# One attention-and-experts layer on eight cores: first quad of heads in two pairs, keys used from PSUM, float32 scores on row halves, masks of two quads by TensorE

## The chip, the cores and the metric
The program runs on the 8 cores of one Trainium2 chip. Each core takes one of eight sequences (256 tokens, width 128) with all the weights, and no core waits for another. The time is device microseconds of the slowest core.

## What is computed
The layer is attention A, a mixture of experts, attention B, and the experts again, each added to `x`. The change lies in attention A alone:

```python
kv = x @ Wkv;  k, v = kv[..., :64], kv[..., 64:]
q = layer_norm(x, gamma) @ Wq                      # 16 heads of 64
k = concat([null_k (2 rows), k]);  v = concat([null_v (2 rows), v])
q = l2norm(q) * q_scale;  k = l2norm(k) * k_scale  # one set of keys for all heads
sim = (q @ k.T) * 8.0                              # 256 queries, 258 keys
sim = where(masked, -max, sim)                     # causal; the first 64 tokens see each other
out = softmax(sim) @ v;  out = out(all heads) @ Wout
```

## The kernel before
Heads go in 8 pairs (`c`) and 4 quads (`g`) of two pairs. Tokens and keys are turned to two blocks of 128 and a rest: a "wide" job scores the first 128 keys against the first 254 queries (`MAIN`) for both heads (`s`) of a pair, a "late" job the second 128 keys against queries 126 to 253 for a quad, and one "ends" job takes the last 2 queries of all heads. `JOBS` lists the 13 jobs in the order in which they are scored, exponentiated and masked. Every engine has its instructions written out in order, and semaphores join them.

- The front: VectorE makes the statistics, TensorE turns the centred tokens, ScalarE writes `xgT`, TensorE projects the queries by quads (`project_queries`) and keys with values (`project_keys`). ScalarE squares, VectorE sums and floors (`query_sums`, `query_squares`), GpSimd raises to the power -0.5 (`query_norms`, `key_norms`, `key_rstds`), VectorE scales from PSUM to `qn` and `kn`. Between them TensorE runs `spin` products on idle data.
- `transpose_queries(g)`: ScalarE (`query_rounded`) and VectorE (`query_rests`) split each transposed head into a rounded part and a rest, stacked on 128 partitions in `q2`; the keys are split in the same way into `k_hi` and `k_lo`. So `sims(j)` is two passes of 128 rows in float32r, one by `k_hi`, one by `k_lo`.
- `exps(j)` on ScalarE, `mask(j)` on GpSimd (select, to zero), then `weigh(g)` on TensorE: probabilities by `vals`, 48 instructions on column halves. `heads_normed`, `transpose_heads`, `heads_take` and `project_out` follow.
- The order on TensorE is sims 0, turn 1, weigh 0, sims 1, turn 2 and 3, weigh 1, sims 2, heads 0, sims 3 and ends, heads 1, weigh 2, and so on. Before them stands, in order, the wait for the transfer `late`, whose `gate` part one small product needs.

```python
transpose_queries(0)
transpose_keys()
project_queries(3)
spin(SPINS_SIMS, ring[1])
...
sims_of(0)
transpose_queries(1)
weigh(0)
```

## Time and profile before

| | us |
|---|---|
| time, median of 3 runs (lowest, highest) | 71.26 (71.11, 73.59) |
| time of the profiled execution | 71.64 |
| its span (core 2; the cores have 68.3 to 69.6) | 69.6 |
| TensorE busy | 60.3 (87%) |
| VectorE busy | 45.0 (65%) |
| ScalarE busy | 32.2 (46%) |
| GpSimd busy | 25.3 (36%) |

The span runs from the first to the last instruction of the slowest core; the profiled time is 2.0 us more than it. PE is TensorE's products, PEld its weight loads, DVE VectorE, ACT ScalarE, POOL GpSimd, SP SyncE; L876 is the helper that issues nearly all products, so a row is told by its tiles. A float32 product appears as two instructions.

### The profile page before, as it was taken

How to read it: one execution, taken by the hardware profiler on the slowest of the kernel's cores; microseconds unless marked ns; L12 is line 12 of the kernel's file. 1: busy time of each engine (PE TensorE's matmuls, PEld its weight loads, DVE VectorE, ACT ScalarE, POOL GpSimd, SP SyncE). 2: the span in 40 equal slices, each digit the busy share in tenths (PEclk: the TensorE clock that was granted, in tenths of full speed). 3: DMA queues.
4: the chain of work that ended last, by engine and by line, in shares of the span. 5: the costliest groups of instructions: out<-in, count | busy, mean ns of one | idle time of the engine just before them, and what ended most of it. 6: DMA issues, size and time to landing. Idle time of an engine off the chain costs nothing.

```text
span 69.6 us, 1582 instructions; the slowest of 8 cores (68.3 to 69.6 us)
## 1 busy us (share of the span) xinstructions
PE 60.3 (87%) x580; PEld 47.6 (68%) x580; DVE 45.0 (65%) x151; ACT 32.2 (46%) x79; POOL 25.3 (36%) x55
## 2 busy tenths in 40 slices
PE   3999999396896979999999989999959999999720
PEld 2567988282685867898899856877937865777410
DVE  0256395739749589748754676999563448879930
ACT  0442319175882997977000035297202462457800
POOL 5300486993495721992000066400040000629200
PEclk9999999999999999999999999999999999999999
DMA  0866288999701444300000000000000000000002
GB/s 0 141 129 223 13 210 176 229 158 161 146 21 49 98 86 99 92 1 0 0 9 0 0 0 9 0 0 0 9 0 0 0 0 0 0 0 0 0 0 75
DMA packets 3671, 3.71 MB, mean 53 GB/s; under 512 B 464, under 2 KB 3280, under 8 KB 3664
## 3 DMA queue, kind: packets, MB, share of 16 engines
q1 hardware_dynamic: 2944, 2.37, 14.4%
q0 software_dynamic: 144, 0.85, 7.6%
q10 hardware_dynamic: 576, 0.40, 3.3%
q8 instruction: 4, 0.07, 0.4%
q14 instruction: 3, 0.02, 0.1%
HBM read 4.34 MB, written 0.13 MB: 64 GB/s over the span
## 4 chain that ended last, share of the span: by engine, by line
PE 56%; DMA 16%; DVE 8%; ACT 7%; issue 4%; POOL 2%; SPq 2%; DVEq 0%; ACTq 0%
PE ring L876 24%; PE two L876 14%; DMA late<-in_late 9%; DMA wq<-in_wq 7%; PE yb L876 4%; ACT hq L868 3%; PE ring L1131 3%; PE tr L876 3%; PE tr L994 2%; DVE q L506 2%; PE tr L918 1%; SPq L270 1%; POOL rstd L302 1%; DVE hv L721 1%; ACT p L786 1%
## 5 line engine op out<-in xcount | busy, mean ns | idle before, releaser
L302 POOL TENSOR_TENSOR rstd<-ve,neghalf 128x2 f32<-128x2 f32 x3 | 2.1, 705 | 22.9 <-DVE ve L406 22.9
L876 PE MATMUL ring<-idle 128*128 128x256 bf16 x56 | 9.4, 311 | 1.1 <-DVE idle L421 1.1
L876 PEld LDWEIGHTS ring<-idle 128*128 128x128 bf16 x56 | 5.9, 110 | 3.0 <-DVE idle L421 1.1
L316 POOL TENSOR_TENSOR rn<-ss,neghalf 128x8 f32<-128x8 f32 x4 | 6.6, 1647 | 1.0 <-DVE ss L493 1.0
L876 PE MATMUL two<-vals,p 128*64 128x65 f32 x192 | 6.7, 224 | 0.2 <-POOL p L327 0.2
L327 POOL TENSOR_SCALAR_AFFINE_SELECT p<-p 128x128 f32<-128x128 f32 (+1 forms) x16 | 4.3, 295 | 6.3 <-ACT p L786 6.1
L876 PEld LDWEIGHTS two<-vals,p 128*64 128x64 f32 x192 | 6.0, 138 | 0.9 <-issue 0.7
L876 PE MATMUL ring<-q,k_hi 128*128 128x508 f32 (+3 forms) x14 | 5.3, 382 | 1.5 <-issue 1.0
L786 ACT ACTIVATE p<-ring,shift 128x508 f32<-128x508 f32 x8 | 5.1, 684 | 3.1 <-PE ring L876 3.1
L876 PE MATMUL ring<-q,k_lo 128*128 128x508 f32 (+3 forms) x14 | 4.9, 371 | 0.1
L876 PE MATMUL ring<-wout,oT 128*128 128x128 f32 x32 | 4.3, 281 | 0.0
L506 DVE TENSOR_TENSOR q<-tr,q 64x512 fp32r<-64x512 f32 x4 | 2.8, 689 | 2.2 <-ACT q L775 2.2
L876 PEld LDWEIGHTS ring<-q,k_hi 128*128 128x128 f32 (+1 forms) x14 | 2.5, 180 | 2.3 <-issue 1.2
L876 PEld LDWEIGHTS ring<-wout,oT 128*128 128x128 f32 x32 | 3.8, 191 | 0.2
L876 PE MATMUL tr<-idle 128*128 128x256 bf16 x26 | 3.8, 272 | 0.0
L817 ACT ACTIVATE xT<-ring 128x256 f32<-128x256 f32 x1 | 0.4, 384 | 7.3 <-PE ring L1100 7.3
L506 DVE TENSOR_TENSOR q<-yb,q 64x512 fp32r<-64x512 f32 x4 | 2.8, 689 | 1.3 <-ACT q L775 1.2
L775 ACT CAST q<-tr 64x512 fp32r<-64x512 f32 x4 | 2.3, 580 | 1.9 <-PE tr L918 1.9
L526 DVE COPY oT<-tr 128x508 f32<-128x508 f32 x3 | 2.1, 685 | 1.7 <-PE tr L994 1.7
L520 DVE TENSOR_TENSOR on<-two,rd 128x256 f32<-128x256 f32 x8 | 3.0, 420 | 0.1
L484 DVE TENSOR_REDUCE ss<-qsq 128x8 f32<-128x512 f32 x3 | 2.0, 682 | 1.6 <-ACT qsq L768 1.6
L876 PEld LDWEIGHTS ring<-q,k_lo 128*128 128x128 f32 (+1 forms) x14 | 2.5, 181 | 0.8 <-DVE k_lo L512 0.5
(236 smaller groups left out, 150.9 us busy)
## 6 DMA issues: line engine op xcount, KB each, us to landing
half<-in_half POOLq DMA_DIRECT2D x1, 832.0 KB, 12.6
wout<-in_wout SPq DMA_DIRECT2D x1, 512.0 KB, 7.2
wdn_wide<-in_half SPq DMA_DIRECT2D x8, 64.0 KB, 2.3
late<-in_late SPq DMA_DIRECT2D x1, 396.0 KB, 6.3
wq<-in_wq SPq DMA_DIRECT2D x3, 128.0 KB, 4.7
wdn_wide<-in_half SPq DMA_DIRECT2D x8, 24.0 KB, 2.4
kvw<-in_kvw ACTq DMA_DIRECT2D x1, 129.5 KB, 4.9
wq<-in_wq ACTq DMA_DIRECT2D x1, 128.0 KB, 5.1
```

The costliest lines, as they stand in the source:

```text
L302: nc.gpsimd.tensor_tensor(rstd[:], ve[:], neghalf[:, 0:TILES], ALU.pow).then_inc(s_rstd, 1)
L316: nc.gpsimd.tensor_tensor(rn[:, g].rearrange("p t h -> p (t h)"), ss[:, g, 1].rearrange("p t h -> p (t h)"), neghalf[:], ALU.pow).then_inc ...
L327: last = nc.gpsimd.affine_select(out=part, in_=part, compare_op=ALU.is_ge, fill=0.0, base=base, pattern=[[0, 2], [step, n]], channel_multi ...
L484: nc.vector.tensor_reduce(ss[:, g, 0].rearrange("p t h -> p (t h)"), qsq[:, g].rearrange("p (h d) -> p h d", d=DH), AX.X, ALU.add).then_in ...
L506: last = tt(q2[other, 2 * g:2 * g + 2, s, :], src[own], q2[own, 2 * g:2 * g + 2, s, :].bitcast(F32), ALU.subtract)
L520: last = tt(on[:, g, t], heads_out[:, t, :, 0:DH], rd[:, g, t].unsqueeze(2).to_broadcast([P, 4, DH]), ALU.mult)
L526: nc.vector.tensor_copy(oT[:, 2 * g:2 * g + 2, 0:MAIN], tr[:, 0:2 * MAIN].rearrange("p (j q) -> p j q", j=2)).then_inc(s_oT, 1)
L775: nc.scalar.copy(q2[own, 2 * g:2 * g + 2, s, :], src[own]).then_inc(s_q_hi, 1)
L786: activate(p0[:, job[1]], src[:, 0:2 * MAIN].rearrange("p (s q) -> p s q", s=2), ACT.Exp, bias=shift[:]).then_inc(s_exp, 1)
L868: activate(hq[:, BLOCK_UNITS[u][0]:BLOCK_UNITS[u][-1] + 1, :], hv[:, BLOCK_UNITS[u][0]:BLOCK_UNITS[u][-1] + 1, :], ACT.Square).then_inc(s_ ...
L876: return nc.tensor.matmul(out_, lhsT, rhs, start=start, stop=stop, skip_group_check=True)
L1131: last = nc.tensor.transpose((ring[k] if e != 1 else ring[3])[:, at:at + P], gate_w[:, t, e:e + 1].to_broadcast([P, P]), ident)
```

## The change
- Quad 0 is projected, squared, summed, scaled and turned as two pairs, each with its own copy to `qT`, one by ScalarE and one by VectorE. Quad 1 is squared and summed in two halves.
- Keys and values stay in PSUM: the null keys come in by one more product (`ident` by `nullpad`), the squares of the keys move to ScalarE, `kn` and `vals` are made from the bank. `kn` goes in two steps, and block 0 is turned and copied first.
- No split in parts: `qT` and `kT` are plain float32, and a score job is a product on partitions 0 to 63 for the first head and one on 64 to 127 for the second, each into its own bank of a pair of banks. There are two such pairs, used in turn by all jobs. The last two queries are copied to `q_ends`, with zeros in the other half.
- Masks of quads 0 and 1: before the scores TensorE writes -1e30 with a bf16 identity by a mask tile; the scores are added to it. The tiles are made by GpSimd at the start. GpSimd goes on masking quads 2, 3 and the ends.
- Order: the wait for `late` comes after the first scores; quad 1 is turned and quad 3 projected inside weigh(0), quad 2 turned inside weigh(1), quad 3 turned after the late scores of quad 2. The transfer `half` is issued by GpSimd after quad 1's power. The spins between projections go from 4 + 8 + 5 to 4, those ahead of them from 6 to 2, the 4 ahead of the scores go. `wup_mixed` is made after `ends_take`.

```diff
@@ -64,16 +65,16 @@
 
 JOBS = [("wide", 0), ("wide", 1), ("late", 0), ("wide", 2), ("wide", 3), ("late", 1),
         ("wide", 4), ("wide", 5), ("late", 2), ("wide", 6), ("wide", 7), ("late", 3), ("ends",)]
-JOB_BANKS = [1, 0, 4, 1, 0, 2, 3, 1, 0, 2, 3, 1, 0]
 RING = 4
-SUMMED_BY_ACT = 1
+MASKED_BY_PE = 2
+POOL_MASKS = [job for job in JOBS if job[0] == "ends" or job[1] // (2 if job[0] == "wide" else 1) >= MASKED_BY_PE]
 LONG_FIRST = (1, 0)
 
 
 
 SPINS_START, SPINS_X, SPINS_HOP, SPINS_NORM, SPINS_EXP = 10, 3, 3, 3, 5
-SPINS_STATS, SPINS_CENTRE, SPINS_TURNED, SPINS_APART = 2, 3, 6, (4, 8, 5)
-SPINS_SIMS, SPINS_LATE = 4, 14
+SPINS_STATS, SPINS_CENTRE, SPINS_TURNED, SPINS_APART = 2, 3, 2, 4
+SPINS_LATE = 14
 
...
-        ends_out = yb[0:HEADS * ENDS, 0:VW]
+        ends_out = tr[0:HEADS * ENDS, 0:VW]
 
         b_sims = [ring[3][:, 0:P], yb[:, 0:SEQ]]
         b_queries = [tr[:, 0:P], ring[0][:, 0:P]]
-        job_banks = ring + [tr]
         y_banks = [(ring[2][:, 0:P], ring[3][:, 0:P])] + [(tr[:, 0:P], yb[:, 0:P])] * 3
-        unit_banks = [two[:, 0], two[:, 1], ring[3][:], ring[2][:], ring[1][:], ring[0][:]]
+        unit_banks = [two[:, 0], two[:, 1], ring[3], ring[2], ring[1], ring[0]]
         shared_banks = [ring[1][:, 0:SEQ], ring[0][:, 0:SEQ]]
-        q_banks = [two[:, 0], two[:, 1], ring[2][:], ring[3][:]]
+        q_banks = [None, tr[:], yb[:], tr[:]]
+        pair_banks = [two[:, c, 0:2 * P] for c in range(2)]
+        pair_turned_banks = [ring[1][:, 0:2 * P], two[:, 0, 0:2 * P]]
+        turned_banks = [None, ring[2], yb, tr]
...
@@ -296,6 +310,16 @@
             nc.gpsimd.memset(vals[:, :, DH:], 1.0).then_inc(s_consts, 1)
             nc.gpsimd.memset(ones[:], 1.0).then_inc(s_consts, 1)
             nc.gpsimd.memset(biased[:, :, EXPERTS:], LARGEST).then_inc(s_consts, 1)
+            nc.gpsimd.memset(q_ends[:], 0.0).then_inc(s_consts, 1)
+            for tile in (identb, wide_mask, late_mask):
+                nc.gpsimd.memset(tile[:], 0.0).then_inc(s_mask_made, 1)
+            pool.wait_ge(s_mask_made, 3)
+            nc.gpsimd.affine_select(out=identb[:], in_=identb[:], compare_op=ALU.not_equal, fill=1.0, base=0,
+                                    pattern=[[-1, P]], channel_multiplier=1).then_inc(s_mask_made, 1)
+            for part, base, step, n in ((wide_mask[:, 0:PREFIX], PREFIX + NULLS - 1, 0, PREFIX),
+                                        (wide_mask[:, PREFIX:], PREFIX + NULLS, 1, KEYS0 - PREFIX), (late_mask[:], 0, 1, P)):
+                nc.gpsimd.affine_select(out=part, in_=part, compare_op=ALU.is_ge, fill=MASKED, base=base,
+                                        pattern=[[step, n]], channel_multiplier=-1).then_inc(s_mask_made, 1)
 
...
+            query_norms(1)
             pool.dma_start(half[:], half_in).then_inc(s_ld_half, 16)
-            query_norms(0)
-            key_norms()
-            query_norms(1)
-            key_rstds()
             query_norms(2)
-            for j in range(3):
-                mask(j)
             query_norms(3)
-            for j in range(3, len(JOBS)):
-                mask(j)
+            for job in POOL_MASKS:
...
             ts(shift[:], bound_max[:, 1:2], 0.0, None, ALU.min).then_inc(s_shift, 1)
-
-            def key_vars():
-
...
-                return g + 1 if g < SUMMED_BY_ACT else g
+                k = got_kv[:, a:b, 0:DH].unsqueeze(2).to_broadcast([P, b - a, 2, DH])
+                r = krn[:, a:b].unsqueeze(2).unsqueeze(3).to_broadcast([P, b - a, 2, DH])
+                tt(kn[:, a:b], k, r, ALU.mult).then_inc(s_kn, 1)
+
+            def pair_sums(c):
+                dve.wait_ge(s_pair_sq, c + 1)
...
-            query_squares(0)
-            keys()
-            queries_scaled(0)
+                                          ring[1][0:DH, h * n:h * n + n].rearrange("p (c q) -> p c q", q=ENDS)).then_inc(s_oT_ends, 1)
+
+            pair_sums(0)
+            key_sums()
+            pair_sums(1)
+            pair_scaled(0)
...
+            half_sums(0)
+            keys_scaled(0, 1)
+            keys_scaled(1, BLOCKS)
+            half_sums(1)
             query_squares(1)
+            pair_scaled(1)
+            values()
+            dve.wait_ge(s_pair_turned[1], 1)
+            nc.vector.tensor_copy(qT[:, 1, :], pair_turned_banks[1]).then_inc(s_pair_qT[1], 1)
+            dve.wait_ge(s_gate_sums_psum, 1)
+            ts(gate_sums[:], two[:, 1, 0:EXPERTS], 0.5, None, ALU.mult).then_inc(s_gate_sums, 1)
+            queries_scaled(1)
             query_sums(2)
-            keys_scaled()
             query_squares(2)
-            query_rests(0)
-            key_rests()
-            queries_scaled(1)
-            values()
-            dve.wait_ge(s_gate_sums_psum, 1)
-            ts(gate_sums[:], yb[:, 0:EXPERTS], 0.5, None, ALU.mult).then_inc(s_gate_sums, 1)
+            heads_normed(0)
+            queries_scaled(2)
             query_sums(3)
             query_squares(3)
-            query_rests(1)
-            queries_scaled(2)
+            heads_normed(1)
             queries_scaled(3)
-            heads_normed(0)
-            query_rests(2)
-            query_rests(3)
-
             dve.wait_ge(s_ld_late, 16)
             ts(ebias_half[:].rearrange("p t e -> p (t e)"), lt("ebias"), 0.5, None, ALU.add).then_inc(s_ebias, 1)
-            heads_normed(1)
             heads_take(0)
             heads_take(1)
+            heads_normed(2)
+            ends_normed()
+            heads_take(2)
+            ends_take()
             dve.wait_ge(s_ld_half, 16)
             for a, b, src in ((0, MAIN_CHUNKS, wup), (MAIN_CHUNKS, CHUNKS, wup_rest)):
                 nc.vector.tensor_copy(wup_mixed[:, a:b, :].rearrange("p j (e r) -> p j e r", r=GRAN),
                                       src.rearrange("p e (j r) -> p j e r", r=GRAN)[:, 0:b - a]).then_inc(s_up_mixed, 1)
-            heads_normed(2)
-            ends_normed()
-            heads_take(2)
-            ends_take()
             heads_normed(3)
             last_heads_take()
...
-                        for h in range(4):
-                            at = slice(t * QCOLS + h * DH, t * QCOLS + h * DH + DH)
-                            last = activate(qsq[:, g, at], q_banks[g][:, at], ACT.Square, accum_out=ss[:, g, 0, t, h:h + 1])
...
-            for g in range(QUADS - 1):
-                query_square(g)
-            query_rounded(0)
-            key_rounded()
-            query_square(QUADS - 1)
+            pair_square(0)
+            key_square()
+            pair_square(1)
+            half_squares()
+            act.wait_ge(s_pair_turned[0], 1)
+            nc.scalar.copy(qT[:, 0, :], pair_turned_banks[0]).then_inc(s_pair_qT[0], 1)
+            keys_turned(0, 1, kT_first)
+            keys_turned(1, BLOCKS, kT_rest)
             act.wait_ge(s_shift, 1)
-            for j in range(3):
-                exps(j)
-            query_rounded(1)
-            for j in range(3, 6):
-                exps(j)
-            query_rounded(2)
-            query_rounded(3)
-            for j in range(6, len(JOBS)):
+            exps(0)
+            query_square(2)
+            exps(1)
+            exps(2)
+            queries_turned(1)
+            query_square(3)
+            exps(3)
+            exps(4)
+            exps(5)
+            queries_turned(2)
+            exps(6)
+            exps(7)
+            exps(8)
+            queries_turned(3)
+            act.wait_ge(s_pair_qT[1], 1)
+            act.wait_ge(s_qT, QUADS - 1)
+            act.wait_ge(s_consts, 6)
+            for s in range(2):
+                rows = slice(s * DH, s * DH + DH)
+                nc.scalar.copy(q_ends[rows, s], qT[rows, :, MAIN:]).then_inc(s_q_ends, 1)
...
@@ -881,12 +916,19 @@
                     mm(dst[:, 0:SEQ], idle[:, 0:P], idle[:])
 
 
+            def project_pair(c):
+                pe.wait_ge(s_xgT, 1)
+                pe.wait_ge(s_ld_wq[0], 16)
+                for t in range(TILES):
+                    last = mm(pair_banks[c][:, t * P:(t + 1) * P], xgT[:, t * P:(t + 1) * P], wq[:, c * P:(c + 1) * P])
+                last.then_inc(s_pair_psum, 1)
+
             def project_queries(g):
-                if g == 0:
-                    pe.wait_ge(s_xgT, 1)
                 pe.wait_ge(s_ld_wq[g], 16)
-                if g == 1:
-                    pe.wait_ge(s_xaT, 1)
+                if g == 2:
+                    pe.wait_ge(s_kT, 2)
...
                 pe.wait_ge(s_ld_kvw, 16)
                 pe.wait_ge(s_xaT, 1)
+                mm(kv_bank[:, 0:P], ident, field(kvw, KVW_AT, "nullpad"), True, False)
                 for b in range(BLOCKS):
-                    last = mm(ring[1][:, b * P:(b + 1) * P], xaT[:, b * P:(b + 1) * P], field(kvw, KVW_AT, "wkv"))
+                    last = mm(kv_bank[:, b * P:(b + 1) * P], xaT[:, b * P:(b + 1) * P], field(kvw, KVW_AT, "wkv"), False, True)
                 last.then_inc(s_kv_psum, 1)
 
-            def transpose_keys():
-                pe.wait_ge(s_kn, 1)
-                for b in range(BLOCKS):
...
+                if a:
+                    pe.wait_ge(s_key_var, 1)
+                for k in range(a, b):
+                    last = nc.tensor.transpose(dst[:, (k - a) * P:(k - a + 1) * P], kn[:, k].rearrange("p a d -> p (a d)"), ident)
                 last.then_inc(s_kT_psum, 1)
 
+            def transpose_pair(c):
+                pe.wait_ge(s_pair_qn, c + 1)
+                for t in range(TILES):
+                    last = nc.tensor.transpose(pair_turned_banks[c][:, t * P:(t + 1) * P], qn[:, 0, t, c * P:(c + 1) * P], ident)
+                last.then_inc(s_pair_turned[c], 1)
...
+                    pe.wait_ge(s_exp, 2)
                 for j in range(2):
                     for t in range(TILES):
                         at = j * SEQ + t * P
-                        last = nc.tensor.transpose((tr, yb)[g % 2][:, at:at + P], qn[:, g, t, j * P:(j + 1) * P], ident)
+                        last = nc.tensor.transpose(turned_banks[g][:, at:at + P], qn[:, g, t, j * P:(j + 1) * P], ident)
                 last.then_inc(s_qT_psum, 1)
 
-            both_parts = ((k_hi, s_k_hi), (k_lo, s_k_lo))
+            def masks(j):
+                job, dst = JOBS[j], score_banks[j % 2]
+                pe.wait_ge(s_mask_made, 7)
+                if j >= 2:
+                    pe.wait_ge(s_exp, j - 1)
+                if j == 0:
+                    pe.wait_ge(s_pair_qT[0], 1)
+                elif j == 1:
+                    pe.wait_ge(s_kT, 1)
...
+                elif j == 3:
+                    pe.wait_ge(s_qT, 1)
+                for s in range(2):
+                    if job[0] == "wide":
+                        mm(dst[:, s, 0:KEYS0], identb[:], wide_mask[:], True, False)
+                    else:
+                        mm(dst[:, s, 0:2 * P], identb[:], late_mask[:].unsqueeze(1).to_broadcast([P, 2, P]), True, False)
 
             def sims(j):
-                job, dst = JOBS[j], job_banks[JOB_BANKS[j]]
-                before = [i for i in range(j) if JOB_BANKS[i] == JOB_BANKS[j]]
-                if before:
...
-                elif JOB_BANKS[j] in (2, 3):
-                    pe.wait_ge(s_qn, JOB_BANKS[j] + 1)
-                if job[0] == "wide":
-                    pe.wait_ge(s_q_lo, job[1] // 2 + 1)
...
+                    g = job[1] if job[0] == "late" else job[1] // 2
+                    if g == 0:
+                        for c in (0, 1) if job[0] == "late" else (job[1],):
+                            pe.wait_ge(s_pair_qT[c], 1)
+                    else:
+                        pe.wait_ge(s_qT, g)
+                    for s in range(2):
+                        rows = slice(s * DH, s * DH + DH)
+                        if job[0] == "wide":
+                            last = mm(dst[:, s, 0:MAIN], kT[rows, 0, :], qT[rows, job[1], 0:MAIN], masked, True)
+                        else:
+                            last = mm(dst[:, s, 0:2 * P], kT[rows, 1, :], qT[rows, 2 * job[1]:2 * job[1] + 2, KEYS0:MAIN], masked, True)
                 last.then_inc(s_sim, 1)
 
             def head_at(c, s):
...
+                def ready(job):
+                    if job in POOL_MASKS:
+                        pe.wait_ge(s_mask, POOL_MASKS.index(job) + 1)
+                    else:
+                        pe.wait_ge(s_exp, JOBS.index(job) + 1)
+
                 if g == 0:
                     pe.wait_ge(s_values, 1)
-                    pe.wait_ge(s_qn, 2)
+                    pe.wait_ge(s_gate_sums, 1)
                 else:
                     pe.wait_ge(s_on, g)
                 for c in (2 * g, 2 * g + 1):
                     if c == 2 * g + 1:
                         between()
-                    pe.wait_ge(s_mask, JOBS.index(("wide", c)) + 1)
+                    ready(("wide", c))
...
                 for c in (2 * g, 2 * g + 1):
                     for s in range(2):
                         last = halves(1, c, s, p1[:, c, s, :], vals[:, 1], False, True)
                 last.then_inc(s_pv, 1)
...
+            moved = shift_ident
+            mm(yb[:, 0:2], moved[:, 0:P], mv[:, :, 1], True, False)
+            mm(yb[:, 1:3], moved[:, P:], mv[:, :, 1], False, True).then_inc(s_var_psum, 1)
+            project_pair(0)
             project_keys()
-            moved = shift_ident
-            mm(yb[:, 0:1], moved[:, 0:P], mv[:, 0, 1:2])
-            mm(yb[:, 1:2], moved[:, P:], mv[:, 0, 1:2], True, False)
-            mm(yb[:, 1:2], moved[:, 0:P], mv[:, 1, 1:2], False, True)
-            mm(yb[:, 2:3], moved[:, P:], mv[:, 1, 1:2]).then_inc(s_var_psum, 1)
-            spin(SPINS_APART[0], tr)
+            project_pair(1)
             project_queries(1)
...
+                sims(JOBS.index(("wide", 2 * g)))
+                sims(JOBS.index(("wide", 2 * g + 1)))
+
+            def late_sims(g):
+                sims(JOBS.index(("late", g)))
+
+            sims(0)
             project_queries(2)
-            spin(SPINS_APART[2], tr)
+            transpose_pair(1)
             pe.wait_ge(s_ld_late, 16)
             pe.wait_ge(s_consts, 4)
-            pe.wait_ge(s_key_var, 1)
-            mm(yb[:, 0:EXPERTS], ones[:], lt("gate")).then_inc(s_gate_sums_psum, 1)
-            transpose_queries(0)
-            transpose_keys()
...
-                        sims(j)
-
-            sims_of(0)
-            transpose_queries(1)
-            weigh(0)
-            sims_of(1)
-            transpose_queries(2)
+            mm(two[:, 1, 0:EXPERTS], ones[:], lt("gate")).then_inc(s_gate_sums_psum, 1)
+            masks(1)
+            sims(1)
+            masks(2)
+            sims(2)
+
+            def turn_second():
+                transpose_queries(1)
+                project_queries(3)
+
+            weigh(0, between=turn_second)
+            masks(3)
+            sims(3)
+            masks(4)
+            sims(4)
+            masks(5)
+            sims(5)
+            weigh(1, between=lambda: transpose_queries(2))
+            wides(2)
+            transpose_heads(0)
+            late_sims(2)
             transpose_queries(3)
-            weigh(1)
...
-            transpose_heads(0)
-            sims_of(3)
+            transpose_heads(1)
+            wides(3)
+            late_sims(3)
             sims(JOBS.index(("ends",)))
-            transpose_heads(1)
             weigh(2)
```

## Rows read from the trace of the kernel before

**Rows 1.** The page: busy time of the engines, and the chain by engine
```profile
PE 60.3 (87%) x580; PEld 47.6 (68%) x580; DVE 45.0 (65%) x151; ACT 32.2 (46%) x79; POOL 25.3 (36%) x55
...
PE 56%; DMA 16%; DVE 8%; ACT 7%; issue 4%; POOL 2%; SPq 2%; DVEq 0%; ACTq 0%
```

**Rows 2.** The chain in order of time: start us, us, what
```profile
7.11 6.29 DMA late<-in_late
...
13.44 0.39 PE yb L876 x2
...
17.66 0.70 ACT p L786
...
18.42 0.57 POOL p L327 x2
...
19.12 1.82 PE two L876 x48
20.94 0.54 issue
...
30.45 1.55 PE two L876 x48
...
48.07 0.11 PE yb L876 x2
```

**Rows 3.** Groups of instructions: busy us, mean ns, then idle before
```profile
L316 POOL TENSOR_TENSOR rn<-ss,neghalf 128x8 f32<-128x8 f32 x4 | 6.6, 1647 | 1.0 <-DVE ss L493 1.0
...
L786 ACT ACTIVATE p<-ring,shift 128x508 f32<-128x508 f32 x8 | 5.1, 684 | 3.1 <-PE ring L876 3.1
...
L484 DVE TENSOR_REDUCE ss<-qsq 128x8 f32<-128x512 f32 x3 | 2.0, 682 | 1.6 <-ACT qsq L768 1.6
...
L308 POOL TENSOR_TENSOR krn<-kss,neghalf 128x3 f32<-128x3 f32 x1 | 0.9, 855 | 0.2 <-DVE kss L465 0.2
```

**Rows 4.** Timeline, 6 to 10 us: start, us, engine line op
```profile
5.88 0.42 DVE L435 COPY xaT<-ring 128x256 f32<-128x256 f32 x1
...
6.95 0.85 PEld L876 LDWEIGHTS ring<-kvw,xaT 128*128 128x128 f32 x6
...
9.07 1.03 PE L876 MATMUL two<-wq,xgT 128*128 128x256 f32 x4
...
9.84 0.35 DVE L461 TENSOR_REDUCE kss<-ksq 128x3 f32<-128x192 f32 x1
```

**Rows 5.** Timeline of TensorE: score jobs, and the last output products
```profile
26.34 0.39 PE L876 MATMUL ring<-q,k_lo 128*128 128x508 f32 x1
...
26.58 0.39 PE L876 MATMUL ring<-q,k_hi 128*128 128x508 f32 x1
...
37.26 1.95 PE L876 MATMUL ring<-wout,oT 128*128 128x128 f32 x16
```

**Rows 6.** Timeline of TensorE around weigh(2), the last transpose in a narrow window
```profile
29.81 0.64 PE L994 MATMUL tr<-shift_ident,on 126*128 126x126 f32 x4
...
30.17 0.27 PE L994 MATMUL tr<-shift_ident,on 128*128 128x128 f32 x1
...
30.38 1.62 PE L876 MATMUL two<-vals,p 128*64 128x65 f32 x48
...
31.93 0.64 PE L876 MATMUL yb<-vals,p_ends 128*32 128x65 f32 x6
```

**Rows 7.** Transfer of `half`, its first reader, then the timeline to 40 us
```profile
half<-in_half POOLq DMA_DIRECT2D x1, 832.0 KB, 12.6
...
L579 DVE COPY wup_mixed<-half x2: 346/382/417, 31.1 to 31.4; 128x1024 bf16<-128x1024 bf16 x1, 128x384 bf16<-128x384 bf16 x1
...
31.32 1.37 ACT L813 CAST wdn_mixed<-wdn_wide 128x1408 bf16<-128x1408 f32 x1 [0.49 <-DMA wdn_wide<-in_half]
...
35.50 0.21 DVE L517 RECIPROCAL rd<-two 128x8 f32<-128x8 f32 x1 [0.75 <-PE two L876]
...
40.03 0.38 ACT L817 ACTIVATE xT<-ring 128x256 f32<-128x256 f32 x1 [7.35 <-PE ring L1100]
```

**Rows 8.** Busy time of each engine in 10 to 15 us, granted clock last but two
```profile
10.00:15.00 5.00, 3.95 (x30) 3.31 (x29) 2.65 (x10) 2.95 (x19) 4.33 (x5) 1.00 1.03 202
```

252 lines of the change are left out of this document (127 added, 125 removed).

## The prediction

> **What bounds the kernel now.** I read the page's busy line and chain first [rows 1]. TensorE is busy for 87% of the span and the chain runs through it for 56%; no other engine is near. The chain in order of time [rows 2] shows three regions. Up to 17.6 us it follows transfers and the making of the first scores: the second link is `late`, landing at 13.40, and TensorE stands before the `gate` product for it although `wq` has long landed. The first exponential starts at 17.66 and the first weighing by values at 19.12. From 21.5 on it is nearly one line of TensorE work; the longest stop in it is the 0.54 us before 21.48. After the attention the two kernels do the same, so I need one anchor: the start of weigh(2), 30.38 [rows 6]. What moves it moves the end.
>
> **How I price TensorE work.** A float32 product is two instructions. Four of them with 256 moving columns take 1.03 us [rows 4], the last one's own 0.38 off and divided by three: 0.21 each. A 128-column one costs 0.11 (16 `wout` instructions in 1.95 less 0.28) [rows 5]. A bf16 one of 128 columns costs 0.055: a pair in 0.11 [rows 2]. A score job of quads now is one pass with `k_hi` and one with `k_lo`, starting 0.24 apart [rows 5]: 0.46 us. A result is there 0.17 us after the last slot.
>
> **Part 1, the scores.** A job becomes two float32 products on 64 rows each. The nearest rows are the weighings, on 64 columns: 48 instructions of 65 columns in 1.62 less 0.22, 0.030 each [rows 6], where the 0.21 for 256 columns makes 0.054 for 65. So two halves of the array work together there. If row halves do the same, a job is two slots of 0.21: 0.43 us, as now. If not, 0.85. I take 0.43, since a column half is the nearest case, and keep the other as a rival. Part 3 of the Trainium skill's "TensorE: Matmul & The Clock Gate" says that products on different row groups run concurrently; no run yet shows it. By it the sum stays at two slots.
>
> A change between full array and half array costs time. The last full transpose starts at 30.17, the first half-array product at 30.38: 0.21 where 0.11 to 0.12 is the pace (a transpose is one instruction: four take 0.64, the last 0.27 of it) [rows 6]. The way back, from weighing to the 32-column products, is 0.15 where the pace in pairs is 0.06: the last weighing ends at 32.00 and takes 0.22, so starts at 31.78, and the next is at 31.93. The first slot of the new shape is also longer than later ones (0.11 against 0.06). I take 0.15 a change; bounds are 0.05 and 0.20. Before, only weighings change shape. Now each group of score jobs does too: with masks between them, jobs 0 to 5 are six visits, jobs 6 and 7 one, job 8 one, 9 to 11 one, and weigh(0) and weigh(1) are now opened up for transposes. By Part 4's list some 13 of these are new and on the path before weigh(2): 2.0 us (0.7 to 2.6). The Trainium skill's "TensorEngine Tiling (Array Packing)", Tiling Modes, says that changing the mode drains TensorE. That rule speaks against this change, and the gap in the rows agrees with it in kind.
>
> **Part 2, masks by TensorE.** Wide: two bf16 products, 0.11. Late: two of 256 columns, 0.22. Over quads 0 and 1 that is 0.9 us on TensorE, and removes the wait of weigh(0) and weigh(1) on GpSimd: there the mask of a wide job takes 0.57 in the chain [rows 2], and afterwards GpSimd is off that path. Making the masks costs GpSimd four memsets and four selects near 0.3 us each (two select in that 0.57), from 2.4 to about 4.5; its next work comes at 7.3, so the price is nothing. If later, masks(0) would wait.
>
> **Part 3, the start.** Step by step [rows 3, 4]. `xgT` is ready at about 6.15 as before. Pair 0 is projected by 6.9 (four slots of 0.11), squared on ScalarE (0.38 for 256 columns [rows 7]) by 7.33, summed on VectorE (0.42 for 256, between 0.35 for 192 and 0.68 for 512) and floored (0.16) by 8.0. The powers on GpSimd take 0.86 and 1.65 for 3 and 8 columns, so 1.0 for 4. Its order is key_rstd, pair 0, keys, pair 1, quad 1: starting at 7.27 (`kvw` had landed when the key products began at 6.95; two small steps on VectorE follow), they end at 8.1, 9.2, 10.05, 11.1, 12.8. VectorE is the longer one here: key sum and floor to 9.2, pair 1's to 9.87, pair 0 scaled to 10.32, half of quad 1 summed to 10.77, key block 0 scaled (0.28) to 11.08, the others (0.42) to 11.52, then the second half, the floor, pair 1 scaled to 12.57, values to 12.95. The keys' second transpose is out at 11.95, ScalarE's copy (0.4 to 0.5) at 12.45. The first scores start at 12.05, the first exponential at 12.7: 5.0 us ahead of 17.66. project_queries(2) waits for that key copy and for a shape change, 12.63 to 13.48; pair 1's transposes are out at 13.86, VectorE's copy (0.42) at 14.3, so sims(1) starts at 14.35. The gate product and masks(1) hide in that wait. `late` is now waited for at 13.7; it landed at 13.40 beside `half`, which now goes later, so it is no longer on the path.
>
> What is queued behind the moved issue of `half` (GpSimd, 0.77 us, now after quad 1's power): only quad 2's power, whose sum is not ready before 15. It goes out at 12.8 instead of 7.70. Even with its old 12.6 us to landing it arrives near 26 instead of 20.3, and SyncE's 16 issues of `wdn_wide` that wait for it end 5.5 us later; ScalarE's cast of `wdn_wide`, now at 31.32 for 1.37 us, ends by 38.3 while ScalarE is next needed at 40.03 [rows 7]. Hidden, with 1.7 us to spare. `wup_mixed` on VectorE moves behind ends_take: 0.76 us, into a gap of 0.75 before heads_normed(3) [rows 7]. Hidden, just; if not, some 0.1 us.
>
> **Part 4, from sims(1) to weigh(2).** sims(1) 0.43, change 0.15, late mask 0.22, change 0.15, sims(2) 0.43, change, weighing of pair 0 0.47, change, transposes of quad 1 0.45, projection of quad 3 0.85, change, rest of weigh(0) 0.93: 18.88. Change, mask 0.11, change, sims(3) 0.43: 19.72. The same for sims(4): 20.56. There are only two score banks, so masks(5) waits for exponential 3, which runs 19.94 to 20.62 (0.68 each [rows 3]): then 0.22 + 0.15 + 0.43 to 21.47. Weigh(1) with quad 2's transposes inside: four terms of work 0.47 + 0.45 + 0.93 and three changes: 23.77. sims(6), (7) and two changes with transpose_heads(0): 25.37; sims(8) waits for exponential 6 (25.25): 25.95. Quad 3's transposes to 26.55, transpose_heads(1) waits for VectorE's copy (0.69), to 27.1. ScalarE: exponentials 7, 8 to 26.86, copy of quad 3 (0.6) to 27.5, two small copies to 28.0. sims(9) 27.55, sims(11) behind exponential 9 at 28.9, the ends behind exponential 10 at 29.55 to 30.3, a change, weigh(2) at 30.45. Before: 30.38. So an opening 5.0 us earlier is given back: 1.9 by the projections of quads 2 and 3 and pair 1's transposes, which lay ahead of the first exponential, 0.7 by masks (masks(1) is hidden), 2.0 by changes of shape, and the remaining 0.5 by waits for copies and for two banks, less the stops that go. Net +0.07 us. The profiled execution took 71.64 (span 69.6), the median of the runs shown is 71.26, 0.38 lower; the forecast is 71.7 on the first, **71.3** on the second.
>
> **The rivals.**
> *A, the chain is shorter.* A change of shape may cost 0.05 instead of 0.15, since a queued weight load may hide it: 13 x 0.1 = 1.3 us, and the waits behind exponentials 9 and 10 in Part 4 may shrink by 0.7. 71.3 - 1.3 - 0.7 = 69.3. For it: the gap from transposes to weighings is only 0.1 over pace, and GpSimd's masks leave the first two weighings. Against: the slot after the gap is long too.
> *B, row halves don't run together.* The score jobs of 0.43 become 0.85; ten stand on the path: 71.3 + 4.2 = 75.5. It decides if the second half's product starts over 0.2 us after the first. For it: no row of before has a row half. Against: the pairs in the weighings.
> *C, the clock falls.* TensorE stood at granted 1.00 throughout, also from 10 to 15 us where it was busy 3.95 of 5 us [rows 8], with 17 idle-data products as filler between projections that are now four. From 9.3 to 14.3 my schedule has it working about 3 of 5 us. If the grant goes from the upper level, 2.4 GHz, to the lower, 1.2, in that stretch or behind it, each microsecond of TensorE work costs another: 2 us gives 73.3. It decides if the granted clock shows under 1.0 in 10 to 20 us.
> *D, the change doesn't start early.* If VectorE's and GpSimd's queue of small steps costs 0.1 us more at ten hand-overs, 72.3; inside the forecast's own range.
>
> **How the numbers follow.** Forecast 50%, 71.3, own range 70.0 to 72.6 (D above; a change at 0.10 below). A 24%, B 10%, C 16%. The range takes A to its middle and C to its upper part and leaves out B: 69.0 to 73.9. A measurement of this kernel can tell about 2%, 1.4 us, from no change: faster than 69.8 is most of A and a little of the forecast, 25%; slower than 72.7 is B, most of C and a little of the forecast, 25%; between, 50%.
>
> **What would show it.** First exponential near 12.7 and sims(1) near 14.35 (Part 3); a score job's four products in two slots of 0.21, not four (Part 1, B); 0.1 to 0.2 us of "issue" idle at each change of shape (A); weigh(2) near 30.4; granted clock 1.00 (C); `late` and the `wdn_wide` cast off the chain. The forecast is wrong if weigh(2) starts over 1.4 us away from 30.4, or if something after the attention moves by itself.

## The result and the profile after

The changed kernel takes 73.30 us, the median of 4 runs (73.11 to 73.47); the kernel before 71.59, the median of 4 on the same chip (71.11 to 73.59). The ratio is 1.026, 95% interval 1.017 to 1.035. Comparisons here leave out executions with a disturbed die or over 1.5% above the fastest of their kernel; where a kernel has a late core (below) only at times, that leaves those executions out too, so counts of late cores and the median of all runs stand beside the ratios.

The forecast was 71.3, the range 69.0 to 73.9. The time lies in the range, but above 72.7, where the prediction put 25%; the likeliest case ("within 2%", 50%) did not come about, though the interval of the ratio begins just under 2%. The first view to read says where the 2 us are: the spans by core.

```profile
core 0: 69.0 us, clock 1.000
...
core 2: 69.4 us, clock 1.000
...
core 6: 71.7 us, clock 1.000
core 7: 69.6 us, clock 1.000
```

Seven cores have 69.0 to 69.6 us; before, all eight had 68.3 to 69.6. One core has 71.7, and the slowest core is the time. In the four runs 1, 2, 1 and 4 of the 8 cores had 71.2 to 71.7, not always the same ones. So two questions: why is a core late by 2.1 us, and what did the other cores do.

Time and span are not the same, and the difference matters below. The profiled execution takes 73.47 us with a span of 71.7, so 1.8 us lie outside the span of its slowest core; before it was 71.64 and 69.6, so 2.0. Over all executions of all versions of the changed kernel this rest is 1.7 to 1.9 us; over those of the kernel before and its versions it is 2.0 to 3.5, mostly 2.1. So some 0.35 us of every comparison between new and old lie outside all that a trace shows, in favour of the new one. The prediction had no term for it, and no run tells what part of the change brings it.

The page, busy shares and chain, answers [rows 1]. The chain of this core is followed back only to 29.45 us, which is why its shares come to 55%; on it, from there to the end, VectorE and ScalarE have 5% each and no transfer stands:

```profile
PE 63.5 (89%) x597; PEld 48.3 (67%) x597; DVE 39.7 (55%) x146; ACT 30.7 (43%) x66; POOL 23.4 (33%) x54
...
PE 42%; ACT 5%; DVE 5%; issue 2%; POOL 1%; DVEq 0%
```

**The late core.** The timeline of core 6 (start, us, engine, line, operation): the four instructions of pair 0, six of the keys, four of pair 1, four of quad 1, the first scores, then the copy and the scores of pair 1:

```profile
6.97 1.20 PE L911 MATMUL two<-wq,xgT 128*128 128x128 f32 x4
...
8.39 1.49 PE L911 MATMUL scores<-kvw,xaT 128*128 128x128 f32 x6
9.67 1.06 PE L911 MATMUL two<-wq,xgT 128*128 128x128 f32 x4
10.53 1.08 PE L911 MATMUL tr<-wq,xgT 128*128 128x256 f32 x4
...
13.54 0.70 PE L911 MATMUL scores<-qT,kT 64*128 64x254 f32 x4
...
15.55 0.42 DVE L576 COPY qT<-two 128x256 f32<-128x256 f32 x1 [1.42 <-PE two L955]
...
16.12 0.70 PE L911 MATMUL scores<-qT,kT 64*128 64x254 f32 x4 [0.36 <-DVE qT L576]
```

And the same instructions on core 2:

```profile
6.22 0.71 PE L911 MATMUL two<-wq,xgT 128*128 128x128 f32 x4 [0.56 <-ACT xgT L772]
...
6.99 0.83 PE L911 MATMUL scores<-kvw,xaT 128*128 128x128 f32 x6
7.66 0.61 PE L911 MATMUL two<-wq,xgT 128*128 128x128 f32 x4
8.11 1.03 PE L911 MATMUL tr<-wq,xgT 128*128 128x256 f32 x4
...
11.10 0.70 PE L911 MATMUL scores<-qT,kT 64*128 64x254 f32 x4
```

And the busy times of core 6 from 8 to 10 us, the granted clock last but two:

```profile
8.00:10.00 2.00, 2.00 (x11) 2.00 (x11) 0.58 (x2) 0.47 (x2) 1.12 (x2) 1.00 0.57 154
```

The same four products of pair 0 take 1.20 and 0.71 us, the same six key products 1.49 and 0.83. From the start of the six to the start of what follows it is 1.28 us (8.39 to 9.67) and 0.67 (6.99 to 7.66), so 0.21 and 0.11 a slot: half pace against full. From 10.53 on the two agree: the four products of quad 1, 256 columns each, take 1.08 and 1.03. The first scores of core 6 start at 13.54, those of core 2 at 11.10, and nothing behind them makes up the 2.4 us. Of these 0.75 had arisen before pair 0 (6.97 against 6.22), 1.7 arise between pair 0 and the first scores (6.57 us against 4.88). The granted clock of core 6 is given as 1.00 where it runs at half pace, so in this stretch the pace of equal products is the evidence and that column is not. On every core of both kernels the first idle-data products run at that pace and TensorE steps up at some point; on core 2 it had done so before 6.22, on core 6 after 9.9. I call a core on which the first projections still run at half pace a late core.

A late landing of the tokens is an obvious other cause: on core 6 TensorE stands 0.46 us for them. But on core 7 it stands longer, and its projections run at full pace:

```profile
4.00 1.28 PE L911 MATMUL scores<-idle 128*128 128x256 bf16 x5 [0.57 <-DMA x_sb<-in_x]
...
6.62 0.71 PE L911 MATMUL two<-wq,xgT 128*128 128x128 f32 x4 [0.26 <-ACT xgT L772]
```

**The front, and the shape of the array.** First core 6 in a window that ends 0.06 us after the first row-half product has started: two instructions had started by then (the second 7 ns behind), and both together took 0.48 us; the whole job, four instructions, took 0.70. Then the same core from 20 us: two wide jobs of quad 1, sims(3) and sims(4), with the weight load of the mask between them, weigh(2), and four later instructions of other engines:

```profile
13.54 0.48 PE L911 MATMUL scores<-qT,kT 64*128 64x254 f32 x2
```

```profile
21.08 0.70 PE L911 MATMUL scores<-qT,kT 64*128 64x254 f32 x4
...
21.71 0.11 PEld L911 LDWEIGHTS scores<-wide_mask,identb 128*128 128x128 bf16 x2 [0.33 <-issue]
...
21.93 0.70 PE L911 MATMUL scores<-qT,kT 64*128 64x254 f32 x4
...
32.45 1.62 PE L911 MATMUL two<-vals,p 128*64 128x65 f32 x48
...
33.81 1.36 ACT L848 CAST wdn_mixed<-wdn_wide 128x1408 bf16<-128x1408 f32 x1 [0.77 <-DMA wdn_wide<-in_half]
...
37.57 0.21 DVE L532 RECIPROCAL rd<-two 128x8 f32<-128x8 f32 x1
...
42.10 0.38 ACT L852 ACTIVATE xT<-scores 128x256 f32<-128x256 f32 x1 [6.93 <-PE scores L1182]
```

Row halves do run together (rival B is out). A wide job with its mask takes 0.84 or 0.85 us from start to start, 21.08 to 21.93: two slots of 0.21 are 0.43, a change back to the full array takes 0.20 (the next starts 0.63 after the first, 21.71), the mask 0.11, the change to halves 0.10. The two changes make 0.30 together, the forecast 0.15 each. The way back takes 0.20 between products of one data type too: the first scores start at 11.10 on core 2, the projection of quad 2 at 11.73. [rows 6] shows such a gap before the change, there between transposes on the full array and weighings on 64 columns.

**What lies behind.** On core 6 `half` lands 8.8 us after its issue instead of 12.6 [rows 7]. The cast starts at 33.81 instead of 31.32 and ends 6.9 us ahead of ScalarE's next use at 42.10. The reciprocal of the last quad starts at 37.57 with no gap ahead of it where there were 0.75 us; `wup_mixed`, 0.69 here, just fits.

```profile
half<-in_half POOLq DMA_DIRECT2D x1, 832.0 KB, 8.8
```

### The profile page after: what moved, and what is told of

It is laid out like the page before. It is cut to its first block, busy times and chain, and to the rows that moved or that the text cites. A ratio compares the mean times of both kernels' runs of the same rounds, so it can differ in the third digit from the quotient of the medians.

```text
span 71.7 us, 1612 instructions; the slowest of 8 cores (69.0 to 71.7 us)
## 1 busy us (share of the span) xinstructions
PE 63.5 (89%) x597; PEld 48.3 (67%) x597; DVE 39.7 (55%) x146; ACT 30.7 (43%) x66; POOL 23.4 (33%) x54
## 4 chain that ended last, share of the span: by engine, by line
PE 42%; ACT 5%; DVE 5%; issue 2%; POOL 1%; DVEq 0%
PE scores L911 19%; PE two L911 9%; ACT hq L903 3%; PE tr L911 3%; PE scores L1213 3%; PE yb L911 3%; POOL rstd L326 1%; DVE hv L736 1%; PE scores L1311 1%; PE yb L1064 1%; PE scores L1322 1%; PE scores L1182 1%; DVE gates L730 1%; ACT xT L852 1%; ACT xT L889 1%
## 5 line engine op out<-in xcount | busy, mean ns | idle before, releaser
L911 PE MATMUL scores<-idle 128*128 128x256 bf16 x52 | 9.2, 319 | 1.6 <-DVE idle L447 1.1
L326 POOL TENSOR_TENSOR rstd<-ve,neghalf 128x2 f32<-128x2 f32 x3 | 2.1, 698 | 23.2 <-DVE ve L432 23.2
L911 PE MATMUL scores<-qT,kT 64*128 64x254 f32 (+1 forms) x48 | 7.9, 416 | 1.1 <-issue 0.4
L911 PEld LDWEIGHTS scores<-idle 128*128 128x128 bf16 x52 | 5.6, 113 | 3.4 <-DVE idle L447 1.1
L805 ACT ACTIVATE p<-scores,shift 128x508 f32<-128x508 f32 x8 | 5.3, 682 | 4.3 <-PE scores L911 4.3
L911 PEld LDWEIGHTS scores<-qT,kT 64*128 64x128 f32 x48 | 3.9, 185 | 2.8 <-issue 2.4
L911 PE MATMUL scores<-wout,oT 128*128 128x128 f32 x32 | 4.3, 281 | 0.0
L911 PEld LDWEIGHTS scores<-wout,oT 128*128 128x128 f32 x32 | 3.8, 191 | 0.2
L807 ACT ACTIVATE p<-scores,shift 128x512 f32<-128x512 f32 x4 | 2.8, 688 | 1.3 <-PE scores L911 1.3
L863 ACT ACTIVATE hr<-two 128x512 bf16<-128x512 f32 x4 | 2.3, 596 | 1.5 <-PE two L911 1.4
L903 ACT ACTIVATE hq<-hv 128x512 bf16<-128x512 bf16 x4 | 2.4, 630 | 0.4 <-DVE hv L736 0.4
```

The costliest lines, as they stand in the source:

```text
L326: nc.gpsimd.tensor_tensor(rstd[:], ve[:], neghalf[:, 0:TILES], ALU.pow).then_inc(s_rstd, 1)
L805: activate(p0[:, job[1]], src[:, :, 0:MAIN], ACT.Exp, bias=shift[:]).then_inc(s_exp, 1)
L807: activate(p1[:, 2 * job[1]:2 * job[1] + 2].rearrange("p c s q -> p s c q"), src[:, :, 0:2 * P].rearrange("p s (c q) -> p s c q", c=2), AC ...
L863: activate(hr[:, 2 * u - 2:2 * u, :], UP_BANKS[i].rearrange("p (a b) -> p a b", a=2), ACT.Relu).then_inc(s_relu, 1)
L903: activate(hq[:, BLOCK_UNITS[u][0]:BLOCK_UNITS[u][-1] + 1, :], hv[:, BLOCK_UNITS[u][0]:BLOCK_UNITS[u][-1] + 1, :], ACT.Square).then_inc(s_ ...
L911: return nc.tensor.matmul(out_, lhsT, rhs, start=start, stop=stop, skip_group_check=True)
```

## The experiments

### The late step up: more or less filler

Edit of `turned6`, the changed kernel:

```diff
-SPINS_STATS, SPINS_CENTRE, SPINS_TURNED, SPINS_APART = 2, 3, 2, 4
+SPINS_STATS, SPINS_CENTRE, SPINS_TURNED, SPINS_APART = 2, 3, 6, 4
```

> The changed kernel with 6 instead of 2 idle-data products behind the first transposes. Theory 1, the step up comes late: with only 2, TensorE stays at half pace on some core until about 11 us, 2.1 us on the slowest core. With 6 every core has 128-column float32 slots of 0.11 us by 7 us, all spans lie within 69.0 to 70.0, the time is 71.3 to 71.9, that is level with the kernel before. Theory 2, the slow core has another cause (the landing of its tokens or weights): the filler changes nothing, one to four cores stay near 71.5, the time stays 73.0 to 73.5, or grows by the 0.4 us of the four products.

Measured: median of all ten runs 72.40, of all 13 of the kernel before 71.98; the ratio of those compared 1.001 (0.996 to 1.006). Six of ten executions have no core over 70.6; in the other four one or two cores have 71.2 to 72.8, so it is rarer, not gone, and theory 1 with its "every core" and spans of at most 70.0 holds in part. Level in time is not level in span: in the executions compared the slowest core has 70.2 us in the median, 69.7 before, and the rest outside the span (1.8 against 2.1) makes up most of that. On core 5 of it, to be compared with `grouped_quad0` below, first scores, sims(1), sims(2) and weigh(0):

```profile
11.43 0.70 PE L911 MATMUL scores<-qT,kT 64*128 64x254 f32 x4
...
14.01 0.70 PE L911 MATMUL scores<-qT,kT 64*128 64x254 f32 x4 [0.36 <-DVE qT L576]
...
14.97 0.70 PE L911 MATMUL scores<-qT,kT 64*128 64x256 f32 x4
...
15.60 0.62 PE L911 MATMUL two<-vals,p 128*64 128x65 f32 x13
```

Core 1 of the profiled execution is a late one. Its tokens landed late (the statistics start at 4.05 us, on cores 0, 2 and 7 at 2.92 to 3.45), the filler ahead of them ran dry for 0.92 us, and its four instructions of pair 0 take 1.17:

```profile
4.35 1.28 PE L911 MATMUL scores<-idle 128*128 128x256 bf16 x5 [0.92 <-DMA x_sb<-in_x]
...
8.29 1.17 PE L911 MATMUL two<-wq,xgT 128*128 128x128 f32 x4
```

Behind them it is at full pace, and from pair 0 to the first scores it takes 5.3 us against 4.9 on core 5. Most of its 2.2 us behind core 5 has arisen ahead of pair 0 (8.29 against 6.57), by the late tokens and by six fillers at half pace, which then stand in the way themselves.

Edit of `before_turned2`, the kernel before:

```diff
-SPINS_STATS, SPINS_CENTRE, SPINS_TURNED, SPINS_APART = 2, 3, 6, (4, 8, 5)
+SPINS_STATS, SPINS_CENTRE, SPINS_TURNED, SPINS_APART = 2, 3, 2, (4, 8, 5)
```

> The kernel before with 2 instead of 6 of these products and nothing else. Theory 1: some cores step up late here too; its first products then take 0.21 a slot instead of 0.11 until about 10 us, of which the wait for late hides about 1 us, so 0.3 to 1.2 us slower. Theory 2: the pace of the first stage is as before, time within 0.2 us of the kernel before.

Measured: 73.03, ratio 1.018 (1.012 to 1.024). In its four executions 2, 1, 2 and 1 cores have 70.3 to 71.3, the others mostly 68.3 to 69.6. The four query products of quad 0, on core 1 (late) and core 2:

```profile
6.36 2.08 PE L876 MATMUL two<-wq,xgT 128*128 128x256 f32 x4 [0.49 <-ACT xgT L757]
8.23 1.49 PE L876 MATMUL ring<-kvw,xaT 128*128 128x128 f32 x6
```

```profile
6.25 1.13 PE L876 MATMUL two<-wq,xgT 128*128 128x256 f32 x4 [1.05 <-ACT xgT L757]
7.21 0.83 PE L876 MATMUL ring<-kvw,xaT 128*128 128x128 f32 x6
```

2.08 against 1.13, 1.49 against 0.83. Theory 1 holds: four idle-data products fewer, with nothing else changed, make the old kernel slower by 1.8%. This is the cleanest evidence that the missing filler brings late cores; the new attention isn't needed for it.

Edit of `spins_after`, the changed kernel with its 2 kept:

```diff
 mm(yb[:, 1:3], moved[:, P:], mv[:, :, 1], False, True).then_inc(s_var_psum, 1)
+spin(4, ring[2])
 project_pair(0)
```

> The changed kernel with 2 idle-data products behind the first transposes as it stands, and 4 more behind the two products on the variances, where TensorE waits for xgT. Same number as in turned6, later by 0.4 us. If what counts for the step up is that TensorE works without a stop until the first projections: as turned6, all cores at full pace by 7 us, and no product delayed, 71.3 to 71.9. If it counts only what comes within the first 5.5 us: one or more cores late by 2 us, 73.

Measured: median of all four runs 73.83, ratio of the three compared 1.032 (1.025 to 1.039). In its three executions that are compared, 3, 3 and 2 cores have 71.3 to 72.2. The same number of products, 0.4 to 0.7 us later, does not help. On the late cores they run at half pace ahead of pair 0 and add to the delay. What differs from `turned6` is only the order of four 256-column products and four instructions of two columns. On core 4, a late one, the timeline shows no idle time of TensorE from its first idle-data product to pair 0, so the expectation that no stop is enough is refuted.

Edits of `turned0` (first) and `front14` (second), the changed kernel:

```diff
-SPINS_STATS, SPINS_CENTRE, SPINS_TURNED, SPINS_APART = 2, 3, 2, 4
+SPINS_STATS, SPINS_CENTRE, SPINS_TURNED, SPINS_APART = 2, 3, 0, 4
```

```diff
-SPINS_START = 10
+SPINS_START = 14
...
-SPINS_STATS, SPINS_CENTRE, SPINS_TURNED, SPINS_APART = 2, 3, 2, 4
+SPINS_STATS, SPINS_CENTRE, SPINS_TURNED, SPINS_APART = 1, 1, 2, 4
```

> The changed kernel with no idle-data product behind the first transposes at all, 0 for 2. Theory: the more is taken away, the more cores step up late. With 2 it was 1, 2, 1 and 4 of the 8 cores; with 0 three or more in each execution, each at 71.3 to 71.8, and the time stays 73.1 to 73.6, as a late core costs 2.1 us however many there are. Rival, the number of late cores has nothing to do with it: again 1 to 4, or fewer since the first projections start up to 0.2 us sooner.

> The changed kernel with its 2 idle-data products behind the first transposes, but with 14, 1 and 1 instead of 10, 2 and 3 ahead of the tokens, the statistics and the centring: 16 instead of 15, without the stop of about 0.5 us that TensorE has where the tokens land late. Theory 1, the late step up is brought on by that stop together with the short filler: fewer late cores, slowest spans near 70, 71.8. Theory 2, only work between about 5 and 6 us matters: one or more cores late in each execution as in the changed kernel, 73.1 to 73.9.

Measured: `turned0` 73.30, ratio 1.022 (1.014 to 1.030); three, five, five and two late cores (71.0 to 72.2) in its four executions that are compared, four in the fifth. That is more late cores than with 2 (1, 2, 1 and 4), at about the same price; "three or more in each" missed once. `front14`: median of all ten runs 73.34; eight of the ten have a late core (71.2 or more), five of them one. The ratio of the two without, 1.003 (0.995 to 1.011), speaks for those alone. So filler ahead of the tokens alone doesn't mend it either, as its theory 2 has it. The profiled executions also settle what the stop for the tokens does: core 2 of `front14` and cores 1 and 7 of `turned0` are late without such a stop, cores 3 and 4 of `turned0` stand 0.31 and 0.22 us and are not late. So the stop is neither needed nor enough.

### The shape of the array, and masks

Edits of `grouped` and `grouped_quad0` (both with 6 as in `turned6`; the first has both changes, the second the first only):

```diff
 masks(1)
-sims(1)
 masks(2)
+sims(1)
 sims(2)
...
 masks(3)
-sims(3)
 masks(4)
+sims(3)
 sims(4)
```

> The changed kernel with 6 such products, and masks of two jobs written one after the other ahead of both jobs' scores, in quad 0 and in quad 1: the same products, four changes of shape fewer. If a change costs 0.10 us on the way in and 0.20 on the way back, weigh(2) comes 0.6 us earlier than in turned6, less if an exponential is then what is waited for (0.3 to 0.6). If the gaps are waits for other engines and not for the shape: no difference.

> The changed kernel with 6 idle-data products behind the first transposes, and masks(1) and masks(2) both ahead of sims(1). In grouped the stretch from sims(1) to weigh(0) took 1.06 us against 1.59, 0.22 of it a mask that moved into a wait and 0.31 two changes of shape; the grouping of quad 1 cost 0.1. So weigh(2) - sims(1) is 0.5 us shorter than in turned6, and the time 0.5 us, 0.7%, less, if nothing after it waits for an exponential. Rival: the gain is given back at weigh(0)'s late part or at exponential 3; then equal.

Measured: `grouped` 72.75 over four runs, ratio of the two compared 1.014 (1.005 to 1.024), late cores in the other two; `grouped_quad0` 72.41, 1.011 (1.002 to 1.020). As times both say no gain; the traces say why. Core 5 of `grouped_quad0`, first scores, sims(1) and sims(2) in one row, weigh(0):

```profile
11.31 0.70 PE L911 MATMUL scores<-qT,kT 64*128 64x254 f32 x4
...
13.90 1.13 PE L911 MATMUL scores<-qT,kT 64*128 64x254 f32 x8
...
14.96 0.69 PE L911 MATMUL two<-vals,p 128*64 128x65 f32 x16
```

From sims(1) to weigh(0) it is 1.06 us instead of 1.59 above (14.01 to 15.60), and from the first scores (11.31) to weigh(2) (29.70) 18.39 instead of 18.92 (11.43 to 30.35). The stretch is 0.53 us shorter, as expected: 0.22 a mask that moved into a wait, 0.31 two changes of shape. The time of the slowest core didn't follow: in the profiled execution core 0 has 71.0 and its first scores at 13.37, 2 us after core 5's. In `grouped` the grouping of quad 1 lengthens the way from the second part of weigh(0) to weigh(1) from 3.81 (core 5 of `turned6`) to 3.92, since exponential 3 starts later and masks(5) waits for it.

Edits of `pool_masks` and `pool_masks_first` (with 6 as in `turned6`; `masks` keeps its waits and writes nothing). The diff is that of `pool_masks_first`; `pool_masks` has all six masks in one loop between `query_norms(2)` and `query_norms(3)`:

```diff
-MASKED_BY_PE = 2
+MASKED_BY_PE = 0
...
+for job in POOL_MASKS[:3]:
+    mask(job)
 query_norms(2)
+for job in POOL_MASKS[3:6]:
+    mask(job)
 query_norms(3)
-for job in POOL_MASKS:
+for job in POOL_MASKS[6:]:
     mask(job)
...
+if job in POOL_MASKS:
+    return
```

> The changed kernel with 6 such products, and with the masks of quads 0 and 1 put back on GpSimd (its last power goes behind the masks of quad 1). TensorE loses ten bf16 products and ten changes of shape on the way to weigh(2), about 0.2 us for each wide job and 0.3 for each late one, 1.2 us in all; weigh(0) and weigh(1) wait for GpSimd again, 0.6 us each behind the last exponential of a quad. If masks by TensorE are a gain: weigh(2) 0.3 us or more later than in turned6. If they cost what the rows say: equal or up to 0.5 us earlier. Forecast equal within 0.3 us.

> As pool_masks, but the masks of quad 0 stand ahead of GpSimd's power for quad 2, not behind it. In pool_masks TensorE waited 2.6 us for them, and the granted clock was 0.50 for some 6 us on most cores. Theory 1, it was that queue: now the wait before weigh(0) is under 1.2 us, the granted clock stays at 1.00, and the time is within 1 us of turned6, whose fast runs are level with the kernel before. Theory 2, masks by GpSimd are that dear in this order wherever they stand: time over 74.

Measured: `pool_masks` 76.72 (76.40 to 78.06, 6 runs). Core 0: weigh(0) waits 2.6 us for a mask that stands behind a power of 1.66, and then every product is slow. The second fence has stretches of 2 us with the busy times of PE, PEld, DVE, ACT and POOL; the granted clock is the third number from the end:

```profile
16.29 1.66 POOL L340 TENSOR_TENSOR rn<-ss,neghalf 128x8 f32<-128x8 f32 x1 [1.75 <-DVE ss L524]
17.93 1.03 POOL L355 TENSOR_SCALAR_AFFINE_SELECT p<-p 128x128 f32<-128x128 f32 x4
...
18.62 1.14 PE L913 MATMUL two<-vals,p 128*64 128x65 f32 x16 [2.60 <-POOL p L355]
...
20.59 1.91 PE L913 MATMUL tr<-wq,xgT 128*128 128x256 f32 x4
```

```profile
16.00:18.00 2.00, 0.01 (x1) 0.00 (x0) 0.17 (x1) 0.88 (x2) 1.71 (x2) 0.86 0.72 116
18.00:20.00 2.00, 1.38 (x18) 1.30 (x19) 0.00 (x0) 0.00 (x0) 1.54 (x5) 0.50 1.01 163
20.00:22.00 2.00, 2.00 (x8) 1.60 (x6) 0.00 (x0) 0.59 (x1) 0.00 (x0) 0.50 0.75 155
...
24.00:26.00 2.00, 1.47 (x17) 0.94 (x15) 1.50 (x5) 0.92 (x2) 0.16 (x1) 0.94 0.45 81
```

And core 4 of the same execution:

```profile
16.00:18.00 2.00, 0.00 (x0) 0.00 (x0) 0.00 (x0) 0.42 (x1) 2.00 (x4) 1.00 0.99 186
```

TensorE of core 0 was busy 0.01 of 2 us from 16 to 18; the granted clock falls to 0.50, its lower level, and is back at 0.94 from 24 to 26 (some 6 us after the wait). The four projections of quad 3 take 1.91 instead of 1.03: the same lengthening as on the late cores. From the first scores to weigh(2) core 0 takes 23.2 us (12.30 to 35.51), 5.2 more than `pool_masks_first` below: the wait of 2.6 us became a loss of twice that. On cores 4 and 5 TensorE waits the same 2.6 us and the granted clock stays at 1.00; they take 20.6 us, 2.7 more, so they pay for the wait alone. This was my placing, not the masks.

`pool_masks_first`: median of all 11 runs 71.94, those compared 1.000 (0.996 to 1.004). Core 1:

```profile
11.78 0.70 PE L915 MATMUL scores<-qT,kT 64*128 64x254 f32 x4 [0.22 <-ACT kT L803]
...
14.37 1.13 PE L915 MATMUL scores<-qT,kT 64*128 64x254 f32 x8 [0.48 <-DVE qT L580]
...
15.43 0.69 PE L915 MATMUL two<-vals,p 128*64 128x65 f32 x16
...
15.86 0.54 POOL L355 TENSOR_SCALAR_AFFINE_SELECT p<-p 128x128 f32<-128x128 f32 x2 [1.24 <-ACT p L809]
```

The selects run while quad 1 is turned and quad 3 projected; weigh(0) starts 1.06 after sims(1). From the first scores to weigh(2), 11.78 to 29.75 (its weighing starts there), it is 17.97 us against 18.92 with masks by TensorE. Against that, its first scores start 0.65 us after the second transposes of the keys (11.13) instead of 0.48 in `turned6` (10.95 to 11.43): there masks(0) stood where TensorE now waits 0.22 for `kT`. So masks by TensorE cost 0.95 us behind the first scores and some 0.8 in all, where the prediction had 0.7 for the products and up to 0.15 for each change around them, and the expectation "equal". In span the slowest core of the executions compared has 69.7, in `turned6` 70.2; late cores are not gone here either (71.3 and more in two of the nine executions without a disturbed die).

### The wait for late

Edit of `before_gate_later`, the kernel before: the two lines that wait for `late` and multiply go behind `transpose_queries(0)`, `transpose_keys()` and `project_queries(3)`.

> The kernel before with the wait for late and the gate product moved behind transpose_queries(0), transpose_keys and project_queries(3): one part of the change alone. Theory: on cores where late lands at 13 us or later the first exponential comes up to 0.9 us sooner, and all after it; 0.4 to 0.9 us faster than the kernel before. Rival: the scores wait for VectorE's and ScalarE's splitting anyway, or for GpSimd's powers: within 0.2 us.

Measured: 72.22, ratio 1.012 (1.006 to 1.019), no gain. Its core 4:

```profile
14.36 0.55 PE L904 MATMUL ring<-shift_ident,kn 128*128 128x128 f32 x3 [0.89 <-DVE kn L477]
...
16.10 0.48 PE L876 MATMUL ring<-q,k_hi 128*128 128x508 f32 x1
```

And core 4 of the kernel before:

```profile
14.20 0.55 PE L904 MATMUL ring<-shift_ident,kn 128*128 128x128 f32 x3 [0.71 <-DVE kn L477]
```

The chain of [rows 2] is that of core 2, and there the wait is real: TensorE stands 1.05 us for `late`, and from the key products to the first scores it takes 9.26 us (7.16 to 16.42). On the other seven cores of the same execution `late` has landed when TensorE comes to it; they stand 0.71 us for `kn` from VectorE and take 8.16 to 8.27. In `before_gate_later` all eight cores stand 0.89 us for `kn` and take 8.29 to 8.40. So by these rows the new order costs 0.1 us where `late` lands in time, and saves up to 0.9 only where it doesn't. That the time is 1.2% longer shows in the spans of one execution at most: the slowest core has 69.4, 69.3, 70.6 and 69.3, where the median before is 69.5; the rest outside the span is 2.7, 2.8, 2.1 and 3.0 us instead of mostly 2.1. What makes that rest longer stays open.

### Fillers ahead of the tokens, with the masks on GpSimd

`best` is `pool_masks_first` with the fillers of `front14` ahead, 6 behind; `before_front14` has the same fillers in the kernel before:

```diff
-SPINS_START = 10
+SPINS_START = 14
...
-SPINS_STATS, SPINS_CENTRE, SPINS_TURNED, SPINS_APART = 2, 3, 6, 4
+SPINS_STATS, SPINS_CENTRE, SPINS_TURNED, SPINS_APART = 1, 1, 6, 4
```

> Candidate: pool_masks_first (6 idle-data products behind the transposes, all masks on GpSimd, those of quad 0 ahead of its power for quad 2) with the fillers of front14. weigh(2) starts 18.0 us after the first scores. If front14's filler keeps every core from a late step up: 71.0 to 71.5, that is up to 0.8% under the kernel before. If the longer filler delays the first transposes by the 0.4 us that it adds on cores whose tokens are early: level with it.

> The kernel before with the fillers of front14 and best ahead of the first transposes (14, 1, 1 for 10, 2, 3), its 6 behind them kept. best was 0.9914 of the kernel before. Theory 1, best owes this to its attention: here the ratio is 0.997 to 1.003. Theory 2, it owes it to the fillers alone: 0.988 to 0.995 here too.

Measured: `best` 71.29 (12 runs; all but one 71.14 to 71.34; all 23 of the kernel before 71.81), ratio 0.991 (0.988 to 0.994). One of twelve executions has a late core. `before_front14` 1.002 (0.998 to 1.006). So the fillers alone give nothing to the old kernel, and with the new attention without its masks on TensorE hardly a core is late and the time is 0.9% lower. But the spans do not show this gain: in the executions compared the slowest core has 69.5 us in the median in `best` and in the kernel before, and over all cores the median is 69.2 against 68.9. What `best` is ahead by lies outside the span (1.7 us against mostly 2.1), so the traces do not show that its attention is the faster one.

## Why the prediction held where it did, and what failed

- **The price of a score job, Part 1: held.** Two slots of 0.21, row halves 7 ns apart. Rival B, 10%, is out, by the rows of core 6. Part 3 of the Trainium skill's "TensorE: Matmul & The Clock Gate" says that small products in different parts of the array run concurrently, and the trace agrees (7 ns).
- **The price of a change of shape, Part 1: held as a mean, 0.15.** It is 0.10 on the way in and 0.20 on the way back; `grouped_quad0` gives 0.31 for two. The Trainium skill's "TensorEngine Tiling (Array Packing)", Tiling Modes, says that changing the mode drains TensorE; a gap stands at each change that these rows show, so the trace agrees in kind. Rival A's 0.05 didn't occur.
- **The start, Part 3: its gain held, but only on the cores at full pace.** First scores at 10.9 to 11.5 us on the seven cores, forecast 12.05; the kernel before has 15.3 to 16.4. The working was 0.6 to 1.2 us too long, and it was set against core 2, which has 16.42 because of `late` where the median core has 15.6. The two errors cancel: 4.4 us by the forecast (16.42 to 12.05) and 4.4 from median to median (15.6 to 11.2), and this is luck in part. What failed in this step is the cost of the spins: the prediction priced the removal of filler by what lies between the projections (rival C, 10 to 20 us, a fall), and gave the 4 fewer behind the first transposes no price. They are worth 2.1 us on the slowest core of an execution that has a late one, which is each of the four here and four of the ten of `turned6`. C's number, 73.3, came out, by another mechanism at another place: not a fall later but a step up that comes some 4 us later at the start.
- **Part 4: right in kind, 0.5 short.** From first scores to weigh(2) 18.9 to 19.0 us on every core, forecast 18.40. From sims(0) to sims(1) it is 2.58, forecast 2.30: the copy of pair 1 takes 0.42 as planned, but the transposes ahead of it are out 0.16 later and its hand-over to TensorE takes 0.15 where 0.05 was planned. Then weigh(0) to weigh(1) is 0.15 longer, sims(1) to weigh(0) 0.06. From weigh(1) on 8.85 on core 6 against 8.83.
- **Masks, Part 2: mis-sized in their use.** Taking the wait on GpSimd away was counted as a gain that repays part of their cost, from the 0.57 us of a mask in the chain [rows 2]. But what TensorE stood for it before weigh(0) of the kernel before is 0.16 to 0.18 us on every core, and before weigh(1) nothing. `pool_masks_first` shows no such wait either when the masks stand ahead of the power: 0.8 us of cost in all, no gain.
- **`late`, Part 3: on the path of the core that was read, and of no other.** 1.05 us on core 2 of the kernel before, nothing on its seven others, where VectorE's `kn` is waited for; the forecast made no difference between them.
- **Covers of `half`, `wdn_wide` and `wup_mixed`: held**, by the rows above; `half` even lands sooner.
- **The net, without late cores: held on the slowest core, in part by luck.** Forecast +0.07 us; the slowest of the seven other cores starts weigh(2) at 30.41, the slowest before at 30.38 [rows 6]. But that one had stood for `late`; the typical core got 0.7 slower (weigh(2) at 29.8 to 30.4 against 29.1 to 29.7). That `turned6` against before is 1.001 in time is no proof of the net: its slowest core's span is 0.5 longer, and the rest outside the span is shorter.

Open: what in the order of the products lets `turned6` mostly escape and `spins_after` not; the runs show that filler directly behind the transposes counts and the same filler placed later doesn't. A late landing of the tokens delays a core by itself, but the runs don't show that it makes the step up late. Open, too, is what lies in the time outside the span and why it is shorter in every version of the changed kernel.

## What to carry to other kernels

A few idle products at the head of a kernel are not slack to trim: compare equal products across all cores, and count how many still run at half pace, before and after each edit of the start; one late core of eight is the time. Price masks, transposes and score products by their change of array shape too, and group what has one shape. When the chain of the slowest core names a wait, look whether the other cores have it, and which wait they have in its place, before counting its whole length as a gain. Compare spans beside times: a gain that no span shows is not shown to come from the stage that was changed.

## What was not expected of the hardware

- A wait of TensorE of 2.6 us was followed on core 0 by a fall of the granted clock from 1.00 to 0.50 for about 6 us and cost about twice itself; in this execution six of eight cores show a mean clock below 0.98. On the other two the same wait left it at 1.00 and cost 2.7 us.
- On late cores the granted clock column says 1.00 while equal products start at half the pace (0.21 us a slot against 0.11).
- The way back from row halves to the full array (0.20 us) costs twice the way in (0.10).
